# A transformer block on one core: eight gate and up groups of sequence 14 placed inside the turn of sequence 15's attention

## The edit

The eight gate and up groups of sequence 14 leave turn 17 and stand in turn 16, between slots 40 and 105, with empty slots between them. The router of sequence 14 stands ahead of them, in slots 35 to 38 of turn 16 instead of near its end (slots count from 0). In turn 17 the four down groups of sequence 14 are now what stands between the output product, the router and the position product ("pos", 1) of sequence 15; the slots of the scatters of sequence 14 and of the table move forward with the shorter list. The output bias of sequence 15 is added to the residual by POOL in slots 114 to 120 of turn 16 instead of between the first slots of turn 17.

```diff
--- before.py
+++ after.py
@@ -71,9 +71,9 @@
 GROUPS_1 = ([g for m in range(HG) for w in ("q", "k") for g in ((w, m, 4), ("none", 0, 4))]
             + [g for t in range(TT) for g in (("v", t, 4), ("none", 0, 5))] + [("none", 0, 9 + TT)])
 
-GROUPS_16 = [("none", 0, 4), ("out", 0, 4), ("none", 0, 1), ("out", 1, 4), ("none", 0, 1), ("out", 2, 4), ("none", 0, 1), ("out", 3, 4), ("none", 0, 1), ("pos", 0, 1), ("none", 0, 55), ("router", 0, 4)]
-
-GROUPS_17 = [("out", 0, 4), ("out", 1, 4), ("out", 2, 4), ("out", 3, 4), ("pos", 0, 1), ("gate", 0, 4, 1), ("up", 0, 4, 1), ("gate", 1, 4, 1), ("up", 1, 4, 1), ("router", 0, 4), ("gate", 2, 4, 1), ("up", 2, 4, 1), ("gate", 3, 4, 1), ("up", 3, 4, 1), ("pos", 1, 1), ("down", 0, 4, 1), ("down", 1, 4, 1), ("down", 2, 4, 1), ("down", 3, 4, 1), ("gate", 0, 4), ("up", 0, 4), ("gate", 1, 4), ("up", 1, 4), ("gate", 2, 4), ("up", 2, 4), ("gate", 3, 4), ("up", 3, 4), ("down", 0, 4), ("down", 1, 4), ("down", 2, 4), ("down", 3, 4)]
+GROUPS_16 = [("none", 0, 4), ("out", 0, 4), ("none", 0, 1), ("out", 1, 4), ("none", 0, 1), ("out", 2, 4), ("none", 0, 1), ("out", 3, 4), ("none", 0, 1), ("pos", 0, 1), ("none", 0, 10), ("router", 0, 4), ("none", 0, 1), ("gate", 0, 4), ("none", 0, 4), ("up", 0, 4), ("none", 0, 4), ("gate", 1, 4), ("none", 0, 4), ("up", 1, 4), ("none", 0, 4), ("gate", 2, 4), ("none", 0, 6), ("up", 2, 4), ("none", 0, 6), ("gate", 3, 4), ("none", 0, 6), ("up", 3, 4)]
+
+GROUPS_17 = [("out", 0, 4), ("out", 1, 4), ("out", 2, 4), ("out", 3, 4), ("pos", 0, 1), ("down", 0, 4, 1), ("down", 1, 4, 1), ("router", 0, 4), ("down", 2, 4, 1), ("down", 3, 4, 1), ("pos", 1, 1), ("gate", 0, 4), ("up", 0, 4), ("gate", 1, 4), ("up", 1, 4), ("gate", 2, 4), ("up", 2, 4), ("gate", 3, 4), ("up", 3, 4), ("down", 0, 4), ("down", 1, 4), ("down", 2, 4), ("down", 3, 4)]
 PROJ = ("q", "k", "v")
 
 COUNT = {"xT": TT, "q": 2 * HG, "k": 2 * HG, "v": TT, "out": TT, "router": 1, "gate": 2 * IB, "up": 2 * IB,
@@ -159,10 +159,11 @@
 PLAN_0 = Plan(GROUPS_0, 100, 1, 0, (), {}, S_AT_0, (42, 46, 50, 54))
 PLAN_1 = Plan(GROUPS_1, 126, 1, 0, (), {}, S_AT_1)
 PLAN_16 = Plan(GROUPS_16, 126, 1, ROUTE_NOW, range(1, 1 + 2 * (ROUTE_STEPS - ROUTE_NOW), 2), {0: (*range(31, 37), *range(52, 62, 2), *range(82, 92, 2))})
-PLAN_17 = Plan(GROUPS_17, 0, 3, ROUTE_STEPS, range(1, 1 + ROUTE_STEPS - ROUTE_NOW), {0: range(34, 66, 2)})
-
-
-TABLE_SLOT = 112
+PLAN_17 = Plan(GROUPS_17, 0, 3, ROUTE_STEPS, range(1, 1 + ROUTE_STEPS - ROUTE_NOW), {0: range(24, 56, 2)})
+
+
+LAST_BIAS = {slot: t for t, slot in enumerate((114, 116, 118, 120))}
+TABLE_SLOT = 78
 
 
 def plan_of(i):
@@ -1388,7 +1389,7 @@
             def turn(i, par, proj, attn, fin, nxt):
                 plan = plan_of(i)
                 for slot in range(plan.slots):
-                    if fin and slot in plan.bias:
+                    if fin and i - 2 <= LATE and slot in plan.bias:
                         add_bias(i - 2, plan.bias[slot])
                     if attn and slot in TRI_SLOT:
                         triangles(i - 1, *TRI_SLOT[slot])
@@ -1398,6 +1399,8 @@
                         scales2(i - 2, plan.scale2[slot])
                     if fin and slot in plan.ln2:
                         norm2(i - 2, plan.ln2[slot])
+                    if i == BATCH and slot in LAST_BIAS:
+                        add_bias(i - 1, LAST_BIAS[slot])
                     if nxt and slot in plan.scale1:
                         scales1(i + 1, plan.scale1[slot])
                     if (not isinstance(i, int) or i > 2) and slot in plan.scatter:
```

## The program it belongs to

```python
x = x + attention(layernorm(x), Wqkv, bqkv, Wo, bo)      # per sequence; "+ bo" is the output bias
h = layernorm(x)
shared = (silu(h @ shared_gate.T) * (h @ shared_up.T)) @ shared_down.T
topk_idx, topk_w = router(h)                              # sigmoid scores, 3 of 8 groups, 4 of 32 experts
pos   = rank of the token in its expert's list            # cumulative over all tokens, in order
slots_token[expert * C + pos] = token                     # scatter; an entry past the capacity C is dropped
out   = scatter_add(slots_token, experts(h[slots_token]) * slots_w) + shared
return x + out
```

## Baseline

| what | value |
|---|---|
| time, median of 3 runs | 2185.18 us (2184.58 to 2186.5) |
| the profiled execution's own time | 2187.64 us |
| span in the profile | 2185.9 us |
| PE busy | 2074.6 us (95%) |
| DVE busy | 1508.8 us (69%) |
| ACT busy | 1534.7 us (70%) |
| POOL busy | 1158.8 us (53%) |
| last product of attention weights and values of sequence 15 (PE, L697) | from 1703.55 us, for 4.50 us |
| first matmul of sequence 15's output product | at 1707.98 us |
| first ACT instruction of the experts (L1574) | at 1798.67 us |

### Profiler output for the unedited kernel

How to read it: one execution, slowest core, us unless ns; L and a number is a source line. 1 busy time by engine, 2 the same in 40 slices (tenths; PEclk the granted TensorE clock), 3 DMA queues, 4 the chain that set the end, 5 groups by cost and what they waited for, 6 DMA issues and landing times. The chain is left out here.

```text
span 2185.9 us, 40977 instructions
## 1 busy us (share of the span) xinstructions
PE 2074.6 (95%) x13164; PEld 1041.5 (48%) x13164; DVE 1508.8 (69%) x5004; ACT 1534.7 (70%) x3765; POOL 1158.8 (53%) x1624
## 2 busy tenths in 40 slices
PE   7789999999999999999999999999996889999998
PEld 3334444444444444444444444444442346666665
DVE  5556667777777777777777767777766656676774
ACT  5458787878787878787878778777866226666664
POOL 4225154646464645454545455464635646777775
PEclk9889999999999999999999999999996899999999
DMA  7223343444443434243343434343422428899986
GB/s 252 55 64 105 76 130 81 124 92 111 98 102 96 106 93 117 83 117 108 89 131 72 129 79 123 76 129 84 100 80 60 121 87 224 247 242 255 249 241 135
DMA packets 304904, 271.08 MB, mean 124 GB/s; under 512 B 176689, under 2 KB 230033, under 8 KB 304689
## 3 DMA queue, kind: packets, MB, share of 16 engines
q1 hardware_dynamic: 275056, 225.55, 37.9%
q0 software_dynamic: 28672, 42.12, 9.0%
q10 hardware_dynamic: 960, 0.79, 0.1%
HBM read 128.37 MB, written 56.95 MB: 85 GB/s over the span
## 5 line engine op out<-in xcount | busy, mean ns | idle before, releaser
L851 ACT ACTIVATE junk<-junk,nmax 128x512 f32<-128x512 f32 x960 | 534.6, 564 | 117.7 <-DVE nmax L1164 115.1
L1164 DVE CUSTOM_DVE_ANT_0 junk<-scores,maskrow 128x512 f32<-128x512 f32 (+3 forms) x1024 | 465.6, 486 | 211.3 <-PE scores L671 182.2
L841 ACT ACTIVATE probs<-scores_T 128x512 f32<-128x512 f32 x640 | 371.9, 597 | 48.7 <-PE scores_T L688 48.1
L1369 POOL TENSOR_SCALAR_AFFINE_SELECT probs<-probs 128x256 f32<-128x256 f32 x512 | 192.8, 411 | 307.8 <-ACT probs L841 307.7
L1377 POOL DMA_INDIRECT slots_dram<-rec,idx x256 | 256.0, 1000 | 112.1 <-issue 96.5
L688 PE MATMUL scores_T<-stack_q,stack_k 97*128 97x512 f16 (+3 forms) x1024 | 250.6, 307 | 34.6 <-ACT probs L841 33.2
L671 PE MATMUL scores<-stack_k,stack_q 96*128 96x512 f16 (+3 forms) x1024 | 251.4, 307 | 21.8 <-DVE nmax L1164 20.4
L1362 POOL TENSOR_TENSOR split_q<-glu,split_q 128x512 f16<-128x512 f32 x64 | 76.3, 1192 | 318.0 <-ACT split_q L771 318.0
L217 PE MATMUL dense<-xT,wqkv_hi 128*128 128x512 f16 x512 | 196.1, 383 | 1.5 <-DVE xT L1126 1.5
L218 PE MATMUL dense<-xT,wqkv_hi 128*128 128x512 f16 x512 | 195.2, 381 | 0.0
L219 PE MATMUL dense<-xT,wqkv_lo 128*128 128x512 f16 x512 | 195.1, 381 | 0.0
(11 more groups left out here) (315 smaller groups left out, 5242.7 us busy)
## 6 DMA issues: line engine op xcount, KB each, us to landing
stack_q<-split_q SPq DMA_DIRECT2D x384, 64.0 KB, 2.0
stack_k<-split_k SPq DMA_DIRECT2D x372, 64.0 KB, 2.2
x2n<-in_x SPq DMA_DIRECT2D x64, 256.0 KB, 3.8
x2n_dram<-x2n SPq DMA_DIRECT2D x16, 1024.0 KB
out<-xres SPq DMA_DIRECT2D x63, 256.0 KB, 3.2
xres<-in_x SPq DMA_DIRECT2D x60, 256.0 KB, 3.0
att<-inverses_dram SPq DMA_DIRECT2D x60, 256.0 KB
stack_q<-in_W_gate SPq DMA_DIRECT2D x16, 512.0 KB, 3.6
```

The lines of the kernel that those rows point to most:

```text
L841: act.activation(to, at, ACT.Exp, scale=SCALE / (QS * QS)).then_inc(exp_done, 1)
L851: last = act.activation(x, x, ACT.Exp, scale=-1.0, bias=c["nmax"][:, hg % 2, m:m + 1], accum_out=c["sums"][:, hg % 2, m:m + 1])
L1164: last = dve.tensor_tensor_reduce(out=c["junk"][:, JUNK_AT[f], at:at + cols], in0=ps["scores"][f % 2][:, at:at + cols], in1=c["maskrow"][: ...
L1369: last = pool.affine_select(out=blk, in_=blk, compare_op=ALU.is_ge, fill=0.0, base=0, pattern=[[0, 2], [1, P]], channel_multiplier=-1)
```

## On the chip

The kernel needs nearly the same time, 0.40% more.

The changed kernel takes 2195.81 us (median of 5 runs, 2194.46 to 2196.38) against 2186.5 us for the kernel before on the same chip: 1.0040 times as long, 95% interval 1.0030 to 1.0051, which is 8.7 us more (0.0040 x 2186.5). The two medians as they stand differ by 9.3 us; the text goes by the recorded ratio throughout. The two profiled spans, 2185.9 and 2192.7 us, differ by 6.8 us.

The account below looks back on a forecast made before the run. The last turn's experts were taken to wait for a chain (router, records, scatters, table) held up by PE's program order. 2185.2 us less 9.5 there plus 11 in turn 16 gave about 2186.5 us, range 2178.5 to 2193.

Parts of the forecast that it names:

- this wait: Turn 16, slot 35: PE stands about 7 us for the transposed rows of sequence 14's router, the attention behind it too.
- The cost of the groups in the attention: Turn 16: groups behind a value product delay the next scores by about 4 us, those of the last quarter about 3.
- a faster clock: Turn 16: PE ran this stretch at a granted clock of 0.50; busier, it should get back some 3 us.
- The strongest way to slower: Turn 16: the clock stays at half through the first groups behind the router's wait, doubling two or three; ends at 2192 us.
- Together about 9.5 us come off the last turn: Last turn: records, scatters and table request about 5 us earlier, and the table split sooner after its request; 9.5 us together.
- The two gains of the last turn: Last turn: records about 5 us earlier, and the table split about 2 us after its request instead of 6.5.
- The earlier bias: The output bias of sequence 15, added earlier, returns half a microsecond at most.

## Looking back

### Why the prediction was wrong

The prediction summed a last turn shorter by 9.5 us and a turn 16 (the one with the last attention) longer by 11 us to about 2186.5 us (2186.7 as added up), no change. The kernel took 2195.81 us, 8.7 us more than before by the ratio, outside the range.

The main cause of the loss is the router of sequence 14 that was moved to slot 35 of turn 16. In PE's program the attention's next scores stand behind it, the rows that it reads are still being transposed by DMA (the last landed at 1667.13 us), and PE stands for 7.69 us. Moved alone, with all gate and up groups left where they were, the router makes the kernel 7.0 us slower (1.0032, 1.0019 to 1.0044), most of the 8.7 us; in its profile the attention from there on grows by 8.6 us, 7.9 of them in the quarter with the wait. The prediction had this wait, at "about 7 us", and had its cause right.

The rule behind it is in the Trainium skill too, on the page "PSUM — Partial Sum Buffer", section "Engine vs sequencer instructions": matmuls start and complete in program order. The trace agrees: PE is busy for 0.00 us between 1660 and 1667 us, and the score product that stood at 1661.67 us before comes behind the router's first piece, at 1667.58.

The cost of the groups in the attention was sized at 4 us, as 4 behind the products of attention weights and values plus 3 in the last quarter less 3 given back by a faster clock. It measured 5.3 us over the kernel with the router alone moved. The clock did come back: those products took 2.36 us each in the last three quarters instead of 4.0 to 4.5. But where the groups crowd, PE is the limit even at the full clock: with router and groups 14 slots later and closer together, PE was busy for 15.17 of 16 us in the last quarter, and the attention grew by 9.8 us without any wait for the router. That kernel took 4.2 us more than before (1.0019), so taking the wait away in this manner doesn't save the change.

The strongest way to slower, a clock that stays low through the groups behind the wait, did not happen as told: the score products were back at the full clock (0.38 us instead of 0.6) at 1671.45, 4 us after the wait, and of the groups only part of the first up group ran at the low clock again (granted 0.50 from 1677.8 to 1681.2).

The step that failed is "Together about 9.5 us come off the last turn": about 5 us from routing records of sequence 15 that are written earlier, and 4.5 from a table of slots that is split sooner after its request. 4.9 us came off, from the last normalisation of the attention to the experts' first transposes. Turn 16 grew by 13.9 us instead of 11, 8.6 by the router against 7 and 5.3 by the groups against 4. Of the 7.5 us that the sum missed, 4.6 are thus the last turn's and 2.9 turn 16's.

The two gains of the last turn were there. The table was split 4.6 us sooner after its request (1.94 us instead of 6.54). The records' first step came 3.3 us earlier after DVE's first step on the router's scores (the lines below, before and after): 14.73 us before, 11.46 after.

```profile
1737.03 0.23 DVE L945 TENSOR_SCALAR sig<-sig 128x128 f32<-128x128 f32 x1 [5.25 <-ACT sig L781]
1748.78 0.23 DVE L946 TENSOR_SCALAR sig<-sig 128x128 f32<-128x128 f32 x1 [7.24 <-ACT sig L782]
```

Of the 4.7 us for which the records stood behind the finished routing weights (less than the 5 us that were to be gained), 0.5 were left. But DVE's routing itself, from the scores to the weights, took 10.9 us instead of 10.0. With fewer groups ahead, PE waits 10.22 us for the last sequence's transposed rows instead of 5.83 and then runs at a granted clock of 0.50 until 1752.9, and a down group's copy that DVE makes between routing steps waits 1.11 us for PE. That this is what lengthened the routing is argued, not shown; over the six profiled kernels the routing took 9.5 to 10.9 us.

What the prediction didn't see is behind the split: the experts do not start with the table alone. PE reached the table 6.74 us early, with seven pieces of the shared expert's down product behind it, and DVE's two last copies and its 3.49 us of work on the first expert's weights wait for those pieces. From the split to the experts it took 13.1 us instead of 10.1, and 3.0 us of the gain went back. The experts started 0.50 us after DVE's end, when the gather of the experts' first rows had landed 3.9 us before that end; in the kernel before it was the gather that came last. With the table put at the last slot, behind all down pieces, this distance fell to 10.9 us and the last turn was 7.8 us shorter than before. That shows the wait in the profile; in the whole time only 1.3 us of it could be seen, within the noise.

So the groups' move gives next to nothing. Against the kernel with the router alone moved it costs 5.3 us in the attention and takes 6.2 off the last turn (90.77 to 84.55 us), and the timed runs of the two kernels, 7.0 and 8.7 us over the kernel before, don't tell which is faster. The router's early place, needed to put the groups there, is the loss. The whole change is +13.9 - 4.9 = +9.0 us in the profiles, 8.7 us timed.

The earlier bias gave nothing, as forecast ("half a microsecond at most"): from the last normalisation to the start of the last normalised row on POOL it took 16.13 us before and 16.26 after.

### What to carry to other kernels

Before work is moved into a gap of an engine that runs its program in order, look at what its first instruction waits for at the new place: a group that fills the gap may need data that land only at the gap's end, and then everything behind it stands. Price a gap by what is left of the engine when the clock is back, not by its idle share at the low clock. And when a late wait is pulled forward, look at what stands behind it in program order. Here the next phase started behind the later of two ends, DVE's last instruction and the last gather's landing, and shortening the chain to the one left the other.

### What the runs showed of the hardware

DVE instructions waited for POOL in two places. The last subtraction of turn 16 (aT_lo) took 1.61 us in the changed kernel, where it overlapped POOL's bias additions (the first two lines, DVE and POOL), and 0.69 us in the kernel with the table last, where the same additions had ended 0.3 us before it (the second two lines). POOL's four additions took 4.96 us in both, so only DVE was held up: its instruction ended 0.55 us after the last addition. In the kernel before, a subtraction of another line (split_q) took 1.08 us instead of 0.68 beside such an addition, and ended 0.55 us after it too (the last two lines, POOL and DVE).

```profile
1721.12 1.61 DVE L1217 TENSOR_TENSOR aT_lo<-att,aT_hi 128x512 f16<-128x512 f32 x1 [0.69 <-ACT aT_hi L863]
...
1717.22 4.96 POOL L1387 TENSOR_TENSOR xres<-xres,bo 128x512 f32<-128x512 f32 x4
```

```profile
1723.80 0.69 DVE L1217 TENSOR_TENSOR aT_lo<-att,aT_hi 128x512 f16<-128x512 f32 x1 [0.69 <-ACT aT_hi L863]
...
1718.52 4.96 POOL L1387 TENSOR_TENSOR xres<-xres,bo 128x512 f32<-128x512 f32 x4
```

```profile
1718.83 1.27 POOL L1386 TENSOR_TENSOR xres<-xres,bo 128x512 f32<-128x512 f32 x1
...
1719.57 1.08 DVE L1152 SCALAR_TENSOR_TENSOR split_q<-x2n,split_q 128x512 f16<-128x512 f32 x1
```

The Trainium skill has this on the page "SBUF — State Buffer", section "Who interferes with whom": a DVE instruction with two SBUF inputs contends with a GpSimd instruction that reads SBUF, since its second input comes through a read interface that the two engines share. The trace agrees (1.61 against 0.69 us). Whether the gather issues of 1.97 and 1.92 us beside DVE's weights are the same is open: no run here isolates them, and in the kernel before the third issue took 0.92 us though it ran beside the same instructions of DVE for 0.76 us.
